# Normed rows of channel mixing and similarity attention written by ScalarE instead of VectorE

### Which function is being tuned?

```python
def _layernorm(x, axis=-1, eps=1e-05):
    m = jnp.mean(x, axis=axis, keepdims=True)
    v = jnp.var(x, axis=axis, keepdims=True)
    return (x - m) / jnp.sqrt(v + eps)

x = x + cross_attention(_layernorm(x), ctx, ...)          # xa
x = x + self_attention(_layernorm(x), ...)                # sa
x = x + channel_mix(_layernorm(x), ...)                   # cm
x = x + similarity_attention(_layernorm(x), ctx, ...)     # bi
x = x + windowed_attention_and_gelu_block(x, ...)         # wa, gelu
x = x + mixture_of_experts(x_normed, ...)                 # moe

def channel_mix(x):
    x_prev = jnp.concatenate([zeros, x[:, :-1, :]], axis=1)
    xr = mu_r * x + (1.0 - mu_r) * x_prev
    xk = mu_k * x + (1.0 - mu_k) * x_prev
    r = jax.nn.sigmoid(xr @ W_r.T)
    return r * (jnp.square(jax.nn.relu(xk @ W_k.T)) @ W_v.T)

def similarity_attention(enc, dec):                       # enc: normed x, dec: ctx
    Sim = (enc @ w1)[:, :, None] + (dec @ w2)[:, None, :] + einsum('bid,bjd->bij', enc * w3, dec) + b_sim
    A = softmax(Sim, axis=2)
    hq_hat = einsum('bij,bjd->bid', A, dec)
    Batt = softmax(max(Sim, axis=2), axis=1)
    hc_hat = broadcast(einsum('bi,bid->bd', Batt, enc))
    return concatenate([enc, hq_hat, enc * hq_hat, enc * hc_hat], axis=-1) @ W_qv + b_qv
```

### Which lines change?

The four groups' normed rows of channel mixing and of similarity attention are written by ScalarE as one activation (Identity, with a scale and a bias per row). The scale is the reciprocal deviation. The bias is the mean times it, times -1, and comes from one more instruction of 128x1 on GpSimd behind the power. In each of the two phases the step stands first in ScalarE's tick, at the tick where it stood on VectorE. The semaphore of the reciprocal deviations counts two steps for each group of the two norms, so its offsets are recomputed for all norms; no other instruction changes.

```diff
@@ -192,14 +192,16 @@
 
     SIGNALS = "parts_done moments_done variance_done rstd_done"
 
-    def __init__(self, nc, mem, signals, before, twice=False, first=False):
+    def __init__(self, nc, mem, signals, before, rstd_before, twice=False, first=False, scaled=False):
 
         self.nc, self.kinds, self.before = nc, 2 if twice else 1, before
+        self.rstd_before, self.rstd_steps = rstd_before, 2 if scaled else 1
         self.variance_on_vector = twice or first
         self.parts = mem.sbuf("parts", [P, 2, 6])
         self.moments = mem.sbuf("moments", [P, GROUPS, 2])
         self.variance = mem.sbuf("variance", [P, GROUPS, 2])
         self.rstd = mem.sbuf("rstd", [P, GROUPS, 2])
+        self.shift = mem.sbuf("shift", [P, GROUPS])
         self.parts_done, self.moments_done, self.variance_done, self.rstd_done = signals
 
     def stats_on_vector(self, dve, rows, n):
@@ -229,6 +231,17 @@
         pool.wait_ge(self.variance_done, self.before + n + 1)
         self.nc.gpsimd.tensor_tensor(self.rstd[:, n, 0:self.kinds], self.variance[:, n, 0:self.kinds],
                                      minus_half[:, 0:self.kinds], ALU.pow).then_inc(self.rstd_done, 1)
+        if self.rstd_steps == 2:
+
+            pool.wait_ge(self.rstd_done, self.rstd_before + 2 * n + 1)
+            self.nc.gpsimd.tensor_scalar(self.shift[:, n:n + 1], self.moments[:, n, 0:1], self.rstd[:, n, 0:1], -1.0,
+                                         ALU.mult, ALU.mult).then_inc(self.rstd_done, 1)
+
+    def rows_on_scalar(self, act, out, rows, n):
+
+        act.wait_ge(self.rstd_done, self.rstd_before + 2 * (n + 1))
+        return self.nc.scalar.activation(out, rows[:, n * D:(n + 1) * D], ACT.Identity, bias=self.shift[:, n:n + 1],
+                                         scale=self.rstd[:, n, 0:1])
 
     def rows_on_vector(self, dve, out, rows, n, kind=0):
 
@@ -238,7 +251,7 @@
 
 
         engine.wait_ge(self.moments_done, self.before + n + 1)
-        engine.wait_ge(self.rstd_done, self.before + n + 1)
+        engine.wait_ge(self.rstd_done, self.rstd_before + n + 1)
         return instructions.tensor_scalar(out, rows[:, n * D:(n + 1) * D], self.moments[:, n, 0:1],
                                             self.rstd[:, n, kind:kind + 1], ALU.subtract, ALU.mult)
 
@@ -1209,6 +1222,12 @@
                              stop=True).then_inc(v_product, 1)
 
     def scalar(act, step):
+        g = step.group(NORMED)
+        if g:
+
+            if g.n >= 2:
+                act.wait_ge(turned, g.n - 1)
+            norm.rows_on_scalar(act, xn[:, g.parity, :], x, g.n).then_inc(xn_done, 1)
         g = step.group(COPY)
         if g:
 
@@ -1228,12 +1247,6 @@
             nc.scalar.activation(gate[:, g.parity, :], r_of, ACT.Tanh, scale=0.5).then_inc(gate_done, 1)
 
     def vector(dve, step):
-        g = step.group(NORMED)
-        if g:
-
-            if g.n >= 2:
-                dve.wait_ge(turned, g.n - 1)
-            norm.rows_on_vector(dve, xn[:, g.parity, :], x, g.n).then_inc(xn_done, 1)
         g = step.group(RELU)
         if g:
 
@@ -1420,6 +1433,9 @@
     def scalar(act, step):
         if step.first:
             act.wait_ge(prepared, 2)
+        g = step.group(NORMED)
+        if g:
+            norm.rows_on_scalar(act, xn[:, g.n, :], x, g.n).then_inc(xn_done, 1)
         g = step.group(COPY)
         if g:
 
@@ -1462,9 +1478,6 @@
         if step.first:
             dve.wait_ge(last_loaded, 16 * BG)
             dve.wait_ge(shared["rest_loaded"], shared["rest_count"])
-        g = step.group(NORMED)
-        if g:
-            norm.rows_on_vector(dve, xn[:, g.n, :], x, g.n).then_inc(xn_done, 1)
         g = step.group(X_PART)
         if g:
 
@@ -1990,8 +2003,12 @@
 
         timings = {k: Timing(at[0], [i - at[0] for i in at]) for k, at in START.items()}
         norm_signals = [Memory(nc, stack, f"norm{i}").sems(Norm.SIGNALS) for i in range(2)]
-        norms = [Norm(nc, Memory(nc, stack, f"norm_{k}"), norm_signals[i % 2], i // 2 * GROUPS, twice=(k == "wa"), first=(k == "xa"))
-                 for i, k in enumerate(("xa", "sa", "cm", "bi", "wa", "gelu", "moe"))]
+        ON_SCALAR = ('cm', 'bi')
+        kinds = ("xa", "sa", "cm", "bi", "wa", "gelu", "moe")
+        rstd_before = [sum(GROUPS * (2 if k in ON_SCALAR else 1) for k in kinds[i % 2:i:2]) for i in range(len(kinds))]
+        norms = [Norm(nc, Memory(nc, stack, f"norm_{k}"), norm_signals[i % 2], i // 2 * GROUPS, rstd_before[i],
+                      twice=(k == "wa"), first=(k == "xa"), scaled=(k in ON_SCALAR))
+                 for i, k in enumerate(kinds)]
         shared.update(ones=ones, masked_out=masked_out, minus_half_set=minus_half_set)
         shared["bi_negated"] = mem.sbuf("bi_negated", [P, 2])
         attention_tiles = attention_buffers(Memory(nc, stack, "attention"))
```

### Where does the old version spend its time?

The page is one execution under the profiler, slowest core; times in us unless marked ns, Lnnn a source line. Parts: engine busy times, 40 slices in busy tenths (PEclk is TensorE's granted clock), DMA queues, the critical chain, the costliest instruction groups (busy, mean ns, idle before and its releaser), DMA issues.

```text
span 166.5 us, 5203 instructions; the slowest of 8 cores (164.3 to 166.5 us)
## 1 busy us (share of the span) xinstructions
PE 147.8 (89%) x1808; PEld 118.0 (71%) x1808; DVE 127.5 (77%) x511; ACT 110.3 (66%) x343; POOL 59.0 (35%) x112
## 2 busy tenths in 40 slices
PE   7898899999999998578598879899999699989992
PEld 7775677768767766366376656669988578879992
DVE  0479857978897885587769899999776777588994
ACT  3068788988988989257846456556697495774440
POOL 1442770739570220530023332246650359510000
PEclk9999999999999999999959999999999999999998
DMA  5984999997000000000000000000000000000011
GB/s 127 246 198 123 337 405 326 250 271 273 9 4 2 0 4 0 6 0 4 2 4 0 2 4 0 0 6 0 4 0 4 4 0 0 8 0 0 0 35 32
DMA packets 5227, 11.19 MB, mean 67 GB/s; under 512 B 593, under 2 KB 3409, under 8 KB 5074
## 3 DMA queue, kind: packets, MB, share of 16 engines
q1 hardware_dynamic: 4626, 10.40, 21.1%
q10 hardware_dynamic: 576, 0.46, 0.9%
HBM read 10.60 MB, written 0.26 MB: 65 GB/s over the span
## 4 chain that ended last, share of the span: by engine, by line
PE 60%; DVE 18%; issue 7%; ACT 6%; POOL 4%; DMA 3%; DVEq 0%; SPq 0%; POOLq 0%; ACTq 0%
PE all_banks L419 8%; PE all_banks L463 6%; PE all_banks L1874 6%; PE all_banks L448 5%; PE all_banks L903 5%; PE all_banks L1888 4%; PE all_banks L433 4%; PE all_banks L545 3%; DMA all_constants<-in_constants_dram 3%; PE all_banks L919 2%; PE all_banks L892 2%; PE all_banks L927 2%; PE all_banks L955 1%; DVE xa_masked L611 1%; ACT attention_v_blocks L1016 1%
## 5 line engine op out<-in xcount | busy, mean ns | idle before, releaser
L591 ACT ACTIVATE xa_probs<-xa_masked,xa_neg_max 128x257 f32<-128x257 f32 x64 | 31.8, 503 | 0.5 <-DVE xa_neg_max L611 0.5
L611 DVE CUSTOM_DVE_ANT_0 xa_masked<-all_banks,xa_mask 128x257 f32<-128x257 f32 x64 | 24.5, 421 | 7.5 <-PE all_banks L463 6.7
L575 ACT ACTIVATE xa_probs_t<-all_banks 128x512 f32<-128x512 f32 x32 | 18.9, 591 | 8.2 <-PE all_banks L419 7.5
L419 PE MATMUL all_banks<-all_constants,xa_probs 128*128 128x128 f32 x128 | 20.2, 280 | 1.3 <-ACT xa_probs_t L575 1.0
L419 PEld LDWEIGHTS all_banks<-all_constants,xa_probs 128*128 128x128 f32 x128 | 13.8, 141 | 5.4 <-issue 4.1
L395 POOL TENSOR_TENSOR xa_own_inv<-xa_inv_den,all_constants 128x512 f32<-128x512 f32 x4 | 4.2, 1048 | 23.9 <-DVE xa_inv_den L752 23.9
L1874 PE MATMUL all_banks<-late_x_t,all_matrices 128*128 128x256 f32 x40 | 11.9, 388 | 0.6 <-ACT moe_gate L1903 0.6
L591 ACT ACTIVATION_READ_ACCUMULATOR xa_probs<-xa_masked,xa_neg_max 128x1 f32 x64 | 12.4, 193 | 0.0
L463 PE MATMUL all_banks<-xa_k_t,xa_q_blocks 32*128 32x257 f32 x128 | 11.7, 426 | 0.2
L1888 PEld LDWEIGHTS all_banks<-all_matrices,moe_hidden 128*128 128x128 f32 x72 | 10.4, 191 | 0.8
L1932 DVE SCALAR_TENSOR_TENSOR all_x<-all_banks,late_share,all_x 128x128 f32<-128x128 f32 x36 | 10.1, 343 | 0.5 <-PE all_banks L1888 0.3
(11 more groups left out here) (250 smaller groups left out, 380.8 us busy)
## 6 DMA issues: line engine op xcount, KB each, us to landing
all_matrices<-in_matrices_dram SPq DMA_DIRECT2D x1, 2756.5 KB, 17.0
all_keys<-in_ctx_rows_dram SPq DMA_DIRECT2D x4, 512.0 KB, 14.7
all_keys_t<-in_ctx_t_dram SPq DMA_DIRECT2D x3, 514.0 KB, 13.2
xa_mask<-in_mask_dram SPq DMA_DIRECT2D x3, 514.0 KB, 13.1
all_rows<-in_rows_dram SPq DMA_DIRECT2D x1, 320.5 KB, 17.1
all_keys_t<-in_ctx_t_dram ACTq DMA_DIRECT2D x2, 128.5 KB, 5.0
all_keys_t<-in_ctx_t_dram SPq DMA_DIRECT2D x2, 128.5 KB, 5.0
xa_mask<-in_mask_dram SPq DMA_DIRECT2D x1, 257.0 KB, 5.3
```

The source lines that it names most:

```text
L419: mm = nc.tensor.transpose(turned[:, at:at + P], probs[s % 2][:, 2 * part + i, c * P:(c + 1) * P], const["identity"])
L575: nc.scalar.activation(probs_t[s % 2][:, 2 * part:2 * part + 2, :, :].rearrange("p i c k -> p (i c k)"), turned, ACT.Copy).then_inc(p_copi ...
L591: last = nc.scalar.activation(probs[s % 2][:, i, :], masked[s % 2][:, i, :], ACT.Exp, bias=neg_max[:, s, i:i + 1], scale=-1.0, accum_out=d ...
L611: nc.vector.tensor_tensor_reduce(masked[s % 2][:, i, :], scores[i][:, 0:KEYS], mask_add[:, s * KEYS:(s + 1) * KEYS], 1.0, BIG, ALU.add, AL ...
```

### How fast was the old version?

| | |
|---|---|
| time, median of 3 runs | 172.66 us (168.93 to 173.36) |
| the profiled execution, its own time | 168.28 us |
| its span on the slowest core | 166.5 us (cores: 164.3 to 166.5) |
| PE, matmuls | 147.8 us busy, 89% of the span |
| DVE (VectorE) | 127.5 us busy, 77% |
| ACT (ScalarE) | 110.3 us busy, 66% |
| POOL (GpSimd) | 59.0 us busy, 35% |
| normed rows of cm on DVE | 4 instructions, 336 to 399 ns, at 87.4 to 99.1 us |
| normed rows of bi on DVE | 4 instructions, 340 to 341 ns, at 94.1 to 106.6 us |

### What was expected?

The prediction took VectorE to set the pace where the change acts: 2.1 us off its path less 1.2 us given back in waits leaves 0.9 us, so 172.66 becomes 171.8 us, range 167.5 to 173.6.

### Faster or slower?

The edit cost 2.2% of the run time.

The change made the kernel slower: the ratio to the kernel before is 1.0218, 95% interval 1.0152 to 1.0284. The median went from 170.8 us (168.85 to 173.36, four runs) to 173.12 us (172.01 to 173.97, four runs). The medians are of all runs and the ratio is of the runs in the chip's faster state alone, so it is not the quotient of the medians.

What follows compares the result with a forecast made beforehand.

Steps and rivals of the forecast that it cites:

- Step one: On VectorE's chain of waits, about 94 to 110 us: seven of eight row writes leave the path, 7 x 0.3 = 2.1 us.
- Step two: On ScalarE: the eight row writes, at most 0.46 us each, 3.7 us in all, go into its idle time.
- Step three: GpSimd's extra step, about 0.3 us: bias and scale ready at about 99.1 us, as late as VectorE wrote the rows (99.2).
- Step four: In-order ScalarE: similarity rows half a microsecond later, similar hold-ups in other groups, about 1.2 us given back in waits.
- the place that the prediction worked out: ScalarE's step from 98.5 us: similarity rows move from 98.99 to about 99.5, with about that much slack behind them.
- the first one: Hold-up at the last self attention group, called similar to the half microsecond of the similarity rows; no size of its own.
- Step five: Behind 112 us: TensorE is full and its work begins 0.9 us earlier, so the gain stays.
- The other side that was named: ScalarE's bias wait per channel-mixing group delays VectorE, 0.5 us in eight places: 174.6 us; slower by over 2% had chance 0.06.

### Why was the prediction wrong?

The prediction was 171.8 us, 0.5% less than the 172.66 then measured, by 2.1 us taken off VectorE and 1.2 us given back in waits. The kernel became 2.2% slower (ratio 1.0218, interval 1.0152 to 1.0284), so the change went the other way. That the 173.12 us measured lies inside the range of 167.5 to 173.6 is luck: the range was the wide spread of three runs before, and their median of 172.66 was high. With a fourth run it is 170.8, and over 19 and 25 later runs 169.9 and 170.0.

**The main cause.** The normed rows of channel mixing moved to an engine that works in order and had other work next in line. ScalarE stands at each row step until GpSimd has made variance, power and bias, then writes for 0.49 us, and self attention's work behind it is late. From the first channel-mixing statistics to the first GELU statistics, called the stage here, the kernel takes 43.8 us before and 46.6 after. With only channel mixing's rows moved it takes 46.1, with only similarity attention's 44.1. With the rows left on VectorE and ScalarE merely waiting for the bias at the eight places it takes 44.9 to 45.0. With the first two of channel mixing's four groups back on VectorE it takes 45.1, so these two steps carry 1.5 of the 2.8 us. Without the extra bias instructions it takes 45.1 to 45.6 on seven cores.

**Step one, relieving VectorE takes 2.1 us off the path: this failed.** The chain of waits did run through VectorE almost without a break, and seven row writes did lie on it, which held back the next instruction by 0.26 to 0.41 us each. But a chain names one path, and taking the writes off it shortened nothing. VectorE's busy time fell from 3.71 to 3.12 us in every 4 between 84 and 112 us, on the two cores with a mean clock of 1.00, while the stage grew. The windows' sums and mean lines, before and after:

```profile
sum 28.00, PE 24.44 PEld 18.09 DVE 25.95 ACT 16.55 POOL 10.93; mean PE 3.49 PEld 2.58 DVE 3.71 ACT 2.36 POOL 1.56
```

```profile
sum 28.00, PE 21.55 PEld 15.80 DVE 21.84 ACT 17.15 POOL 11.89; mean PE 3.08 PEld 2.26 DVE 3.12 ACT 2.45 POOL 1.70
```

With only similarity attention's four writes moved, VectorE was relieved and the stage took 44.1 us, 0.3 more than before. And the kernel in which ScalarE only waits differs from the change in who writes the rows: moving the eight writes from VectorE to ScalarE took the stage from 44.9 or 45.0 to 46.6 us. That is 1.6 to 1.7 us more where the sum had 2.1 us less.

**Step two, eight writes of at most 0.46 us go into ScalarE's idle time and cost nothing: this failed too.** A write takes 0.48 to 0.50 us, against 0.34 to 0.40 on VectorE. ScalarE does have the time, 2.45 of 4 us busy. But free time on the average says nothing of the order: what matters is what stands behind the step when it waits. In the kernel where ScalarE only waits, self attention's last value blocks (ScalarE's copies of a TensorE product that TensorE needs next) start 1.88 us behind the first channel-mixing statistics, when the bias is there. With the write in front of them they start at 2.28.

The Trainium skill, page "ScalarE: Activation LUTs", section "What ACT_TABLE_LOAD costs", puts an activation with immediate scale and bias at 186 ns plus 0.833 ns per column, and each per-partition operand at 93 ns more. An estimate from that page is 186 + 107 + 2 x 93 = 479 ns for 128 columns with both; the trace agrees, with 482 to 496 ns.

**Step three, the bias ready as late as VectorE wrote the rows before: nearly right.** In the four groups of channel mixing the write began 1.82, 1.72, 2.00 and 1.84 us behind the start of the statistics before and 1.88, 1.87, 2.02 and 1.99 after. But it is longer. For the last group it ends 2.48 us behind them against 2.18, so the rows of that group were ready 0.3 us later.

**Step four, hold-ups of about half a microsecond each, 1.2 us in all: right as a sum for the waits, wrong in where they fall.** The kernel in which ScalarE only waited at the eight places and wrote nothing lost 1.1 to 1.2 us of stage. That the sums agree is partly luck, since the largest hold-up was not seen. At the place that the prediction worked out, the last group of channel mixing, the similarity rows came 0.7 us later and VectorE's minimum behind them only 0.2. That is the first one, which was named but not worked out. With the change it delayed self attention's last value blocks by 1.56 us and the second group's statistics by 1.34 us.

What can have hidden it is that the profile read was that of the slowest core, on which TensorE ran at 0.63 of its clock from 84 to 88 us:

```profile
84.00:88.00 4.00, 3.66 (x77) 2.71 (x75) 2.49 (x9) 2.35 (x7) 1.21 (x3) 0.63 0.01 4
```

There the value blocks waited for TensorE anyway until 1.79 us behind the first statistics, which looks like room for a step that is ready at 1.88:

```profile
86.11 1.14 ACT L1016 ACTIVATE attention_v_blocks<-all_banks,all_constants 128x128 f32<-128x128 f32 x4 [1.35 <-PE all_banks L955]
```

On a core with full clock they started at 0.72, and there was no room. This is not the whole error, as such a core loses too: its stage was 45.1 us before and, on a core with a like stretch (0.64), 46.6 after.

**Step five, what the stage gains or loses stays to the end: right**, with the sign turned. From the first GELU statistics to the end both kernels take 37.1 us.

**The other side that was named**, ScalarE's wait for the bias in each group, is in kind what happened. It was taken as equal sizes of 0.5 us at eight places, 4.0 - 2.1 = 1.9 us in all. The loss was 2.8 us and uneven: 1.5 of it came with the first two groups of channel mixing, and nothing was saved against it.

**Is it only a wrong place in ScalarE's order?** No. With channel mixing's step two ticks later in ScalarE's program, behind self attention's last value blocks, the first hold-up vanished (value blocks back at 0.72 us) and the stage took 47.0 us, longer still: the rows came later, and TensorE stood 0.8 to 1.3 us at their transpose with other products behind it. This had been expected to win nearly everything back.

**What stays open.** The 1.3 us that remain with the first two groups on VectorE were located (0.7 by the fourth statistics of channel mixing, 1.3 by the second of windowed attention) but not divided by cause. How much of the 1.6 to 1.7 us that come with ScalarE's writes is their length, and how much the rows' being late, was not separated. The stage explains 1.7% of the 2.2%; the rest lies within the interval of the ratio. Three cores of the profiled run after had a stage of 47.5 to 48.1 us and low-clock stretches in it (core 0 was at 0.50 from 88 to 92 us); three cores before had 44.9 to 45.2. Whether the change makes such stretches more frequent was not settled.

### What carries over to other kernels?

Before moving a step to an engine with free time, look up what stands behind it in that engine's order, and when the step's last input is ready: the waiting there delays all that follows on that engine, which can make a chain critical that was not. Putting the step later in the same queue is no cure by itself: here the next engine then stood for it, and the stage grew from 46.6 to 47.0 us. A small instruction more in such a chain is paid for each time: eight of 0.27 us cost 1.0 to 1.5 us of the stage. Read the slack of a wait on a core that had its full clock, not on the slowest one.

### What did the runs show of the hardware?

- The Identity activation with scale and bias per partition took 0.48 to 0.50 us for 128x128 float32 read from SBUF, where VectorE's subtract and multiply took mostly 0.34. The similarity rows, the same form read from PSUM, took 0.44 to 0.46.
- A 128x1 multiply on GpSimd took 0.26 to 0.28 us on one core with the change (up to 0.33 in the other kernels), and behind the power that it depends on it began 0.09 us late: 0.37 us from power to bias.
- A stretch of low TensorE clock can hide a loss. Before, a core at 0.63 of its clock from 84 to 88 us had a stage of 45.1 us against 43.8 on a full clock; after, core 1 had 0.64 in that window and the same stage as core 7 on full clock (46.6 us both), since ScalarE was waiting for GpSimd anyway.
- VectorE's row write of 128x128 took 0.52 us on seven cores of the kernel with the first two groups back on VectorE, where a GpSimd add of 128x128 had started 0.01 us before it (core 3). Before, the add had started 0.38 us ahead of it and the write took 0.34 (core 4). What makes the difference was not tested.
